# Sums and convolution in 64x64 quarters of TensorE's array, an earlier first dt, and a reordered search

### Which function is being tuned?

```python
proj = x @ W_in                                  # x: (8, 2048, 256), D_INNER = 512
u, z = jnp.split(proj, 2, axis=-1)
uc = silu(causal_depthwise_conv(u, conv_w, conv_b))          # 4 taps
dt_r, Bm, Cm = jnp.split(uc @ W_x, [32, 48], axis=-1)
dt = softplus(dt_r @ W_dt + b_dt)
# scan, 16 states n: h = exp(dt*A)*h + dt*uc*B ;  y = sum_n h_n * C_n
y = selective_scan(uc, dt, A, Bm, Cm, D_param) * silu(z)     # + uc * D_param inside
x1 = layernorm(x + y @ W_out)
_, idx = top_k((xn @ router_weight.T + router_bias).T, capacity)   # xn: rms norm of x1
```

### What does the change do?

`convolve` takes two channel blocks at once; each tap has four products of 64 rows by 64 columns, two to each of two PSUM banks, in place of two products of the whole array. The columns of `W_in` and rows of `conv_w` are reordered so that a pair's halves come out in order. `sum_h` is four such products under one wait and one signal. `under` and `turn_y` follow the new layout. The first chunk's exps, log and dt come before ScalarE's part of the second front, with five of the six dt operations, and the product with `uc`, on VectorE. In the search, `key` and `bit` are updated during the product, `cand` follows `take` directly, the loop is unrolled, and the first 15 bits are counted on a bf16 copy of the upper halves of the logits. The tables of places are new.

```diff
-    order = [(name, j // PARTS.get(name, 1)) for _, _, j, name in uses if j % PARTS.get(name, 1) == 0]
...
+        if part == 0:
+            order += [(name, 2 * use), (name, 2 * use + 1)] if name == "conv" else [(name, use)]
...
-            def convolve(g, m, k):
+            def convolve(g, pair, k):
                 if k == 0:
-                    bank("conv", g, m, [(halo_put, g, None), (u_copied, g, m)])
-                mm = pe.matmul(front("conv", m), conv_d[:, m, k, :], u[:, m, k:k + CH],
-                               start=k == 0, stop=k == TAPS - 1, skip_group_check=True)
-                if k == TAPS - 1:
-                    mm.then_inc(conv_made.sem, 1)
+                    bank("conv", g, 2 * pair, [(halo_put, g, None), (u_copied, g, 2 * pair + 1)])
+                    bank("conv", g, 2 * pair + 1)
+                    pe.sem_inc(pe_waited, 1)
+                for half in range(2):
+                    rows = slice(half * HP, (half + 1) * HP)
+                    out = front("conv", 2 * pair + half)
+                    for part in range(2):
+                        m = 2 * pair + part
+                        mm = pe.matmul(out[part * HP:(part + 1) * HP, :], conv_d[rows, m, k, rows], u[rows, m, k:k + CH],
+                                       start=k == 0, stop=k == TAPS - 1, skip_group_check=True)
+                    if k == TAPS - 1:
+                        mm.then_inc(conv_made.sem, 1)
...
-                for m in range(M):
-                    mm = pe.matmul(sum_ps[:, q - 2, m * P:(m + 1) * P], uc[:, slot, m, q * P:(q + 1) * P], d_diag[:, m, :],
-                                   start=m == 0, stop=False, skip_group_check=True)
+                for block in range(2):
+                    at = (2 + block) * P + (q - 2) * HP
+                    for m in range(M):
+                        mm = pe.matmul(sum_ps[block * HP:(block + 1) * HP, q - 2, m * P:(m + 1) * P],
+                                       uc[:, slot, m, at:at + HP], d_diag[:, m, :],
+                                       start=m == 0, stop=False, skip_group_check=True)
...
-            def sum_h(s, q, last):
-                scaled.wait_ge(pe, s, q - 2)
-                pe.matmul(sum_ps[:, q - 2, :], ident[:], chT[:, q - 2, :], start=False, stop=last,
-                          skip_group_check=True).then_inc(summed.sem, 1)
+            def sum_h(s, last):
+                scaled.wait_ge(pe, s)
+                pe.sem_inc(pe_waited, 1)
+                for half in range(2):
+                    rows = slice(half * HP, (half + 1) * HP)
+                    for block in range(2):
+                        mm = pe.matmul(sum_ps[block * HP:(block + 1) * HP, half, :], ident[rows, rows], chT[rows, block, :],
+                                       start=False, stop=last, skip_group_check=True)
+                mm.then_inc(summed.sem, 1)
...
                     turn_h(s, slot, 3)
-                    sum_h(s, 2, n == 0)
                     others(n + 0.3)
-                    sum_h(s, 3, n == 0)
+                    sum_h(s, n == 0)
                     turn_h(s, slot, 1)
...
             for m in range(M):
                 parts_dt(first, 0, m)
+            for m in range(M):
+                exp_dt(first, m)
+            log_dt(first, 0)
             put_halo(first + 1, False)
...
-            for m in range(M):
-                exp_dt(first, m)
-            log_dt(first, 0)
...
+            def sum_first():
+
+                ln_made.wait_ge(dve, first)
+                dve.tensor_tensor(dt[:, 0], dt[:, 0], dtu[:, 0], ALU.add).then_inc(dt_ops.sem, 1)
...
+                uc_made.wait_ge(dve, first)
+                dve.tensor_tensor(dtu[:, 0], dt[:, 0], uc[:, 0], ALU.mult).then_inc(dt_ops.sem, 1)
...
-            for k in range(6):
-                sum_dt(first, 0, k)
...
+                    def keep(round_):
+
+                        wait(dve, key_ops, round_)
+                        dve.scalar_tensor_tensor(key[:], take[:], bit[:, 0:1], key[:], ALU.bitwise_and,
+                                                 ALU.bitwise_xor).then_inc(key_ops, 1)
+
+                    def search(no, round_, high):
+
+                        wait(dve, key_ops, round_)
+                        count_at_least(high)
+                        keep(round_)
+                        wait(dve, key_ops, round_ + 1)
+                        dve.tensor_scalar(bit[:], bit[:], 1, None, ALU.logical_shift_right).then_inc(key_ops, 1)
+                        wait(dve, key_ops, round_ + 2)
+                        dve.tensor_tensor(rest[:], key[:], bit[:, 1:2], ALU.bitwise_xor).then_inc(key_ops, 1)
+                        wait(dve, totalled, no + 2)
+                        dve.tensor_scalar(take[:], cnt_ps[:, 0:1], float(K), -1.0, ALU.is_ge,
+                                          ALU.mult).then_inc(key_ops, 1)
+                        wait(dve, key_ops, round_ + 4)
+
+                        dve.scalar_tensor_tensor(cand[:], take[:], bit[:, 0:1], rest[:], ALU.bitwise_and,
+                                                 ALU.bitwise_xor).then_inc(key_ops, 1)
```

More of the change, by code:

```diff
@@ L14 @@
 DP = 96
[L18 to L27, removed]
+PE_AT = dict(x=(0.0, 0.0, 0.3, 0.6), c=1.6, dt=(2.0, 2.0, 2.6, 3.6), under=(1.0, 1.3), y=(2.3, 3.0, 3.3, 4.3),
+             out=(4.6, 4.6, 5.3, 5.6), u=(5.6, 6.0, 6.0, 6.3, 6.6, 7.0, 7.3, 7.3), conv=(8.0, 8.0, 8.3, 8.6, 9.6,
+             10.3, 10.6, 11.0), xn=(11.6, 12.3), route=12.6, logits=15.6, z=(13.0, 13.3, 13.6, 13.6, 14.0, 14.0,
+             15.0, 15.0), skip=(14.3, 15.3))
+ACT_AT = dict(sum=(0.6, 0.8), x=1.3, c=1.6, dt=(2.0, 2.3, 2.8, 3.6), exp=(3.3, 4.3, 4.6, 5.3), ln=5.8, halo=2.8,
+              u=(6.3, 6.8, 7.3, 7.3), conv=(8.8, 9.3, 11.3, 11.6), silu=13.6, x1=(6.3, 7.8, 8.0, 9.3), row=(7.6,
+              8.3, 10.0, 10.8), xn=(11.3, 12.3), z=(13.3, 13.8, 14.3, 15.6), skip=(14.6, 15.6), exps=14.8,
+              logits=15.8, probs=15.8)
+DVE_AT = dict(gate=(2.6, 3.0, 3.6, 4.0), add=(5.3, 6.0), norm=6.0, logits=13.6, probs=15.6)
+POOL_AT = dict(dt=(9, 9, 12, 12, 13, 15), root=8)
 class Count:
@@ L103, in mamba_phase @@
     TURN = (2, 0, 3, 1)
+    HP = P // 2
     ON_ACT, ON_DVE = (2, 3), (0, 1)
@@ L109, in mamba_phase @@
     PARTS = dict(x=M, u=KD, conv=TAPS, z=KD, out=2)
-    order = [(name, j // PARTS.get(name, 1)) for _, _, j, name in uses if j % PARTS.get(name, 1) == 0]
+    order = []
+    for _, _, j, name in uses:
+        use, part = divmod(j, PARTS.get(name, 1))
+        if part == 0:
+            order += [(name, 2 * use), (name, 2 * use + 1)] if name == "conv" else [(name, use)]
     assert len(order) % 2 == 0
@@ L187, in mamba_phase @@
         waited, pool_waited, sp_waited = sem("waited"), sem("pool_waited"), sem("sp_waited")
+        pe_waited = sem("pe_waited")
         xT_in, xk_in, stored = signal("xT_in", 16), signal("xk_in", 16), signal("stored", 48, 1)
@@ L202, in mamba_phase @@
         turned = signal("turned", Q, 4, 1)
-        added, scaled, summed = signal("added", 2, 2, 1), signal("scaled", 2, 2, 1), signal("summed", 2, 2, 1)
+        added, scaled, summed = signal("added", 2, 2, 1), signal("scaled", 2, 2, 1), signal("summed", 1, 2, 1)
         under_made, sum_copied = signal("under_made", 2), signal("sum_copied", 2)
@@ L425, in turn_h @@
                 t.then_inc(turned.sem, 1)
-            def sum_h(s, q, last):
-                scaled.wait_ge(pe, s, q - 2)
-                pe.matmul(sum_ps[:, q - 2, :], ident[:], chT[:, q - 2, :], start=False, stop=last,
-                          skip_group_check=True).then_inc(summed.sem, 1)
+            def sum_h(s, last):
[7 more added lines that the diff above has]
+                mm.then_inc(summed.sem, 1)
             def turn_y(c, slot, m):
                 out = bank("y", c, m, [(added, step(c, -1), None), (sum_copied, c, None)])
+                halves = out[:, 2 * P:].rearrange("p (a b i) -> p b a i", a=2, b=2)
                 for q in range(Q):
-                    t = pe.transpose(out[:, q * P:(q + 1) * P], yT[:, slot, q, m * P:(m + 1) * P], ident[:])
+                    t = pe.transpose(out[:, q * P:(q + 1) * P] if q in ON_DVE else halves[:, q - 2],
+                                     yT[:, slot, q, m * P:(m + 1) * P], ident[:])
                 t.then_inc(y_turned.sem, 1)
@@ L472, in _ @@
                     project_u(first, 0, m, k)
-            for m in range(M):
+            for pair in range(M // 2):
                 for k in range(TAPS):
-                    convolve(first, m, k)
+                    convolve(first, pair, k)
             for m in range(M):
@@ L483, in _ @@
                     project_u(first + 1, 1, m, k)
-            for m in range(M):
+            for pair in range(M // 2):
                 for k in range(TAPS):
-                    convolve(first + 1, m, k)
+                    convolve(first + 1, pair, k)
             for m in range(M):
@@ L545, in _ @@
                 turn_h(s, 3, q)
-            for q in ON_ACT:
```

(64 more changed lines are left out.)

### What did one profiled run look like?

How to read it: one execution, slowest core, us unless ns; L and a number is a source line. 1 busy time by engine, 2 the same in 40 slices (tenths; PEclk the granted TensorE clock), 3 DMA queues, 4 the chain that set the end, 5 groups by cost and what they waited for, 6 DMA issues and landing times. The chain is left out here.

```text
span 5275.5 us, 73356 instructions
## 1 busy us (share of the span) xinstructions
PE 4703.6 (89%) x22170; PEld 2920.5 (55%) x22170; DVE 3920.5 (74%) x4943; ACT 3440.9 (65%) x5547; POOL 3843.5 (73%) x1394
## 2 busy tenths in 40 slices
PE   6999999999999999999999999999981399999990
PEld 3555555555555555555555555555551266666660
DVE  1898888889888888888888888888876633343324
ACT  3788788878778777887888777788860122232225
POOL 3787888888777888887888888888850167777753
PEclk8999999999999999999999999999995699999995
DMA  1111111112111111111111111111111133323328
GB/s 48 57 50 57 50 57 50 54 57 69 50 50 57 49 57 50 49 61 61 59 49 57 50 49 57 50 62 55 65 41 22 44 69 75 84 67 74 73 45 262
DMA packets 172965, 322.46 MB, mean 61 GB/s; under 512 B 36776, under 2 KB 142444, under 8 KB 151708
## 3 DMA queue, kind: packets, MB, share of 16 engines
q1 hardware_dynamic: 127004, 266.34, 15.5%
q0 software_dynamic: 28672, 34.69, 4.2%
q10 hardware_dynamic: 16896, 16.78, 0.9%
HBM read 246.28 MB, written 71.47 MB: 60 GB/s over the span
## 5 line engine op out<-in xcount | busy, mean ns | idle before, releaser
L932 POOL TENSOR_TENSOR sb_h<-sb_dtu,sb_b_row 128x2048 f32<-128x2048 f32 x512 | 2317.7, 4540 | 559.7 <-PE hT_ps L423 555.4
L805 DVE TENSOR_TENSOR_SCAN sb_h<-da_ps,sb_state,sb_h 128x512 f32<-128x512 f32 x1536 | 1909.0, 1272 | 117.5 <-ACT da_ps L638 98.5
L638 ACT ACTIVATE da_ps<-sb_dt,sb_a_neg 128x512 f32<-128x512 f32 x2050 | 1391.7, 688 | 180.7 <-DVE sb_h L805 160.0
L423 PEld LDWEIGHTS hT_ps<-sb_ident,sb_h 128*128 128x128 f32 x8208 | 991.1, 143 | 816.3 <-issue 472.3
L423 PE MATMUL hT_ps<-sb_ident,sb_h 128*128 128x128 f32 x8208 | 1195.5, 279 | 122.5 <-ACT sb_chT L648 95.9
L429 PE MATMUL sum_ps<-sb_chT,sb_ident 128*128 128x512 f32 x2052 | 1138.6, 641 | 8.6 <-ACT sb_chT L648 8.1
L648 ACT ACTIVATE sb_chT<-hT_ps,sb_cT 128x512 f32<-128x512 f32 x1026 | 702.5, 685 | 380.3 <-PE hT_ps L423 375.1
L821 DVE SCALAR_TENSOR_TENSOR sb_yT<-hT_ps,sb_cT,sb_yT 128x512 f32<-128x512 f32 x1026 | 752.9, 734 | 141.4 <-PE hT_ps L423 137.2
L805 DVE TENSOR_TENSOR_SCAN sb_h<-da_ps,sb_h 128x512 f32<-128x512 f32 x512 | 607.5, 1212 | 171.0 <-POOL sb_h L932 100.5
L360 PE MATMUL f_ps<-sb_u,sb_conv_d 128*128 128x512 f32 x1088 | 536.2, 593 | 0.0
L429 PEld LDWEIGHTS sum_ps<-sb_chT,sb_ident 128*128 128x128 f32 x2052 | 340.5, 200 | 333.4 <-ACT sb_chT L648 221.0
(11 more groups left out here) (161 smaller groups left out, 5227.4 us busy)
## 6 DMA issues: line engine op xcount, KB each, us to landing
sb_b_row<-b_rows SPq DMA_DIRECT2D x130, 1024.0 KB, 4.8
sb_w<-in_W SPq DMA_DIRECT2D x32, 1024.0 KB, 6.4
rows_table<-sb_row SPq DMA_DIRECT2D x33, 544.0 KB
sb_xT<-in_xT SPq DMA_DIRECT2D x34, 512.0 KB, 4.2
sb_xk<-in_x SPq DMA_DIRECT2D x33, 512.0 KB, 4.1
rows_x<-sb_xk SPq DMA_DIRECT2D x33, 512.0 KB
sb_x_f<-rows_x SPq DMA_DIRECT2D x32, 512.0 KB, 5.2
out<-sb_out_f ACTq DMA_DIRECT2D x32, 512.0 KB, 5.7
```

The source lines that it names most:

```text
L423: t = pe.transpose(hT_ps[:, 0 if q in ON_ACT else 1, m * P:(m + 1) * P], h[:, slot, m, q * P:(q + 1) * P], ident[:])
L638: act.activation(da_ps[:, m % 2, :], dt[:, slot, m, :], ACT.Exp, scale=a_neg[:, m, n:n + 1]).then_inc(decayed.sem, 1)
L805: dve.tensor_tensor_scan(h[:, n % 4, m, :], da_ps[:, m % 2, :], h[:, n % 4, m, :], before, ALU.mult, ALU.add).then_inc(scanned.sem, 1)
L932: pool.tensor_tensor(h[:, n % 4], dtu[:, slot], b_row[:, n // GN % 2, n % GN, :].unsqueeze(1).to_broadcast([P, M, CH]), ALU.mult).then_inc ...
```

### How long did it take before?

| what | value |
|---|---|
| median of 3 runs | 5282.06 us (5280.05 to 5289.94) |
| profiled execution: time, span | 5277.26 us, 5275.5 us |
| TensorE, VectorE, ScalarE, GpSimd busy over the span | 89%, 74%, 65%, 73% |
| loop over the chunks, 117 to 3952 us: length | 3835 us |
| busy in it: TensorE, VectorE, ScalarE, GpSimd | 3641, 3349, 3055, 3105 us |
| TensorE's granted clock in the loop, in the search | 0.97, 0.50 |
| search: one count to the next, rounds | 4.07 us, 31 |
| in a round: count, its read, product, take, key, cand, bit | 2.35, 0.08, 0.58, 0.16, 0.22, 0.16, 0.17 us |
| VectorE's f32 128x2048 operations in the search: two inputs, one input | 2.29, 1.23 us |
| ScalarE's last copy of the front before the loop | 98.69 us, 0.60 us long |

### What happened to the run time?

Run time went down by 1.3%.

The changed kernel takes 5216.14 us (median of 4 runs, 5207.62 to 5222.15), the kernel before 5286.00 us in the runs beside it: a ratio of 0.9871, 95% interval 0.9858 to 0.9884. It is faster by about 70 us, where 216 us had been forecast.

What follows compares the result with a forecast made beforehand. The prediction took TensorE to bound the chunk loop most closely, with VectorE next and setting the pace after the change. From 5282 us it took 175 (loop), 18 (beginning) and 19 (search): 5070 us, range 4970 to 5210 us.

Steps and rivals of the forecast that it cites:

- four quarters to run side by side: Chunk loop, sums and convolution: four quarters replace two whole products; all side by side, half of 867 us goes.
- a third less TensorE time in the two groups: Loop, 1000 to 3000 us: products of the sums (596.5 us) and convolution (270.1 us) on TensorE lose about a third.
- VectorE's 136 us of waits for TensorE: Loop: waits of 69.5, 38.7 and 27.8 us in 2000, 261 us over 3835; two thirds taken, minus 175 us.
- the waits for ScalarE's decays: Loop, 1000 to 3000 us: VectorE's 78.6 us of waits for ScalarE's decays mostly stay.
- the beginning 18 us: Before the first scans: six operations move from GpSimd to VectorE, ScalarE's front then sets the start; minus 18 us.
- the search 14 us: Search: 31 rounds of 4.07 us lose two small operations behind the product, about 0.45 us each; minus 14 us.
- 5 us for counts in bf16: Search: the 15 counts in bf16 may be shorter, priced at 5 us.
- The rival: Loop: quarters run one after another, the 867 us double, kernel ends near 6710 us; chance of slower 0.08.

### Why was the prediction right in direction and wrong in size?

The main cause of the small gain is a wait that the quarters bring with them. Four quarters can run side by side in a sum only when both of ScalarE's scaled blocks are there, so the change joins the two sums of a step behind one wait. With this joint sum alone, put into the kernel before with whole products, the loop grew from 3800 to 4083 us, that is by 283 us. Taking the products of sums and convolution in quarters on top of it (that kernel has the new beginning and search too) brought the loop to 3894 us, which repays 189 of the 283 us, and the new places brought it to 3778 us. So 283 us were spent and 305 us won back, and 22 us remain.

The path is one of several orders, and its steps do not simply add. What the joint wait costs at the new places, how the 189 us split between the sums and the convolution, what the new places do to the kernel before, and what each of them gives, was not measured; nor was a joint sum placed behind the step's last transposes. The changed kernel with its two sums taken whole and apart again, as before, has a loop of 3874 us: even without the joint wait the new places and the quartered convolution are 74 us slower than the kernel before. VectorE's waits of 1000 to 3000 us show how the parts trade, in us:

| kernel | for the transposes of the scan's result | for TensorE's other products | for ScalarE's decays |
|---|---|---|---|
| before | 69.5 | 66.5 | 78.6 |
| before, joint sum with whole products | 187.2 | 53.6 | 88.9 |
| after, at the places of before | 76.6 | 55.1 | 112.0 |
| after, with whole products | 194.6 | 12.9 | 131.7 |
| after, with the two sums as before | 100.3 | 14.9 | 135.3 |
| after | 53.1 | 6.1 | 141.2 |

The joint sum lengthens the first column and the quarters shorten it again. The second column falls with the new places, quarters or not, and the third is highest there.

Point by point, by what the prediction said:

- It expected four quarters to run side by side and counted on a third less TensorE time in the two groups. Right, and too careful: from 867 to 454 us of 2000, nearly half. In one step the two sums take 1.02 us up to the next transposes, where two whole products taken together, in the kernel before, took 1.79 us. The Trainium skill, page "TensorEngine Tiling (Array Packing)", section "Key Properties", says that tiles operate independently and can load weights and multiply in parallel; the trace agrees by these numbers.
- It took VectorE's 136 us of waits for TensorE as the price of TensorE's work, scaled them to 261 us of loop, let two thirds go for minus 175 us, and let the waits for ScalarE's decays stay. **This is the step that failed.** It counted what the change takes away and not the waits that it brings: the diff shows `scaled.wait_ge(pe, s)` for both blocks, placed behind the second scaling, and the sum had no term for it. The loop gained 22 us, not 175. The 136 us did fall to 59.2, by more than half, but 60.4 of these 76.8 us are the other products' waits, which the new places took; the transposes' wait, where the quarters should have told, fell by 16.4 us only. In the kernel before, the joint sum alone raised it from 69.5 to 187.2 us of 2000: the transposes that VectorE waits for stand behind the joint sums in TensorE's queue, and in one step of that kernel TensorE idles 0.69 us ahead of these sums and starts the transposes only behind them, though their bank had been free for 0.75 us when the sums began. The Trainium skill, page "TensorE: Matmul & The Clock Gate", section "The mechanism", says that products start and end strictly in program order; that step agrees.
- It said that the 78.6 us of VectorE's waits for ScalarE's decays mostly stay. They rose to 141.2 us. Over the loop that is, as an estimate, 118 us more, against some 145 us less of waits for TensorE. The rise comes partly with the quarters and the joint sum (112.0 us at the places of before) and partly with the new places (131.7 us with whole products); that VectorE, freed from TensorE, waits in the same steps for ScalarE's table loads, Silu and Ln is a likely reading, shown for one step of a chunk only, with a wait of 4.42 us. With the two Silu and the Ln as plain copies the changed kernel took 5070.7 us, 145 us less, so that such blocks still bound it. They explain a part of the lost gain only: whole products cost 360 us more than quarters with these blocks and 432 us more without them.
- It gave the beginning 18 us, because VectorE makes the first dt sooner than GpSimd and the start then hangs on ScalarE's front; it brought 24.7. VectorE does the six operations in 11.8 us, and the first scan does wait for ScalarE. But with whole products the changed kernel starts its first scan at 105.0 us, which is 11.8 us sooner than before; the other 12.9 us come with the quarters, which feed ScalarE's front sooner (its last copy starts at 89.5 us, with whole products at 102.4). The prediction had no term for that, so its 18 us came near by luck.
- It gave the search 14 us for the two small operations and 5 us for counts in bf16; it brought 16.0 in all. The round went from 4.07 to 3.48 us, the extra copy to bf16 cost 1.22 us once, and the bf16 counts brought nothing. The counting line of the kernel after, in f32 and in bf16 (duration in ns, least, median, most):

```profile
L1118 DVE TENSOR_SCALAR_CACHE_REDUCE sb_above<-sb_lg_all,sb_cand x17: 2346/2346/2347, 3926.0 to 4035.6; 128x2048 f32<-128x2048 f32 x17
...
L1118 DVE TENSOR_SCALAR_CACHE_REDUCE sb_above_h<-sb_lg_h,sb_cand x15: 2345/2346/2347, 3929.8 to 3979.3; 128x2048 bf16<-128x2048 bf16 x15
```

- The rival, quarters one after another and 6710 us, did not come: the busy time of the groups halved instead of doubling.

### What carries over to other kernels?

When a cheaper form of an operation needs more of its inputs at once, price the wait that it adds as well as the time that it takes away, on the engine that works in order and for whoever stands in line behind it; here the joint sum alone cost 283 us of loop, and the saving at the same places repaid 189. Test such a bundle by putting the new wait alone into the old kernel. And an engine's waits can't be summed as a gain: look in each step at who would have held it next.

### What did the runs show of the hardware?

Counting with an accumulated sum takes VectorE 2346 ns for 2048 elements in bf16 as in f32, while the same engine's one-input f32 operation without a sum takes 1.23 us.

TensorE's granted clock falls to 1.2 GHz, the lower of its two levels here (the other is 2.4 GHz), in step 2 of many chunks, both before and after, behind small products of 32 rows. That step in two chunks of the kernel before, by the windows view, the second time at the lower clock (length, busy time of TensorE, its weight loads, VectorE, ScalarE and GpSimd, granted clock, share of DMA, GB/s):

```profile
2035.10:2043.20 8.10, 7.87 (x39) 4.25 (x38) 6.21 (x8) 7.40 (x14) 4.48 (x2) 1.00 0.36 136
2150.40:2161.50 11.10, 11.10 (x41) 5.60 (x39) 6.41 (x9) 8.99 (x16) 4.40 (x2) 0.69 0.28 97
```

Over 30 chunks this step lasts 10.98 us in the mean where the clock fell and 8.09 us where it did not. Over the loop the low clock held for 249 us before, 288 us with the joint sum alone, 324 us after, 498 us with the quarters at the places of before and 164 us with the plain copies. Less work for TensorE thus comes with more of the low clock in two of these kernels and with less of it in the third. Comparing long and short instances of the same step, each us at the low clock goes with 0.3 to 0.4 us of step. By that, as an estimate, the low clock costs some 100 us of loop before and with the joint sum alone, 125 us after, and 150 us with the quarters at the places of before. So it took about 25 us of the change's gain, and it has next to no part in the 283 us of the joint sum.
